# Decoder kernel, two layers: expert slots with one register load and their gates, adding row gathers, the first decay factors from TensorE, folds on both row halves

### What does this kernel compute?

```python
# block 1: 16 heads of 64; W_Q, W_K and W_V, W_O only occur as products per head
q, k, v = W_Q @ x, W_K @ x, W_V @ x;  out = sum_heads W_O @ (softmax(causal(k q) / 8) @ v)
# block 3: 14 routed experts, 2 of them for each token, and 2 shared ones
gates = softmax(xf @ router_w);  top_v, top_i = top_k(gates, 2)
masked = zeros.at[top_i].set(top_v);  masked = masked / (masked.sum(-1) + 1e-9)
routed_out = einsum("end,ne->nd", silu(rms(xf) * rw @ W1) @ W2, masked)
x = layernorm(x + routed_out + shared)
# block 4: 8 heads; b = (q * k).sum(-1) / 8, a = -softplus(x @ W_alpha + bias).sum(-1)
ln = logaddexp(a_t + ln, b_t);  nm, sg = log and sign of (decayed state + exp(b_t) * v_t)
y_t = (sg * exp(nm - ln)).sum(-2);  x = layernorm(x + y @ W_o.T)
```

### Which lines change?

- Slot loop: TensorE loads the expert's weight offset from `tei` once per tile instead of twice; the routed weights stand in two tiles W1E and W2E, and `tei` holds the offset itself; the up-projection of a tile stands ahead of the transpose of the next.
- Gates: all steps of VectorE that compute them stand ahead of the slot loop; one-hot products give the gate of each slot, and ScalarE applies it as the scale of the copy out. The order of the shared experts' work, the ranks and the one-hot products is changed (GATES_EXP, RANKS_AT, HOT_AT).
- Rows back: the gathers add to X by the DMA, first those of one choice, then, when they have landed, those of the other; VectorE's combine is gone. Statistics, norm and transposes of the next chunk stand one tile earlier, and two of the softplus sums stand ahead of the last tile.
- Scans: the factors of batch 0 come from selector products on TensorE and two copies by ScalarE; batches 1 to 7 come by the broadcast as before.
- Head: the folds' weights lie on 128 partitions, and the two folds of a pair use rows 0 to 63 and 64 to 127; the first four stand ahead of the context's products, the other four ahead of the context's statistics; the weights for the first four are loaded first.

```diff
-        w64 = {n: sb("w64" + n, [64, H0, 128], F32, wraw) for n in "qkvo"}
+        w64 = {n: sb("w64" + n, [128, PAIRS, 128], F32, wraw) for n in "qkvo"}
...
-        WE = sb("WE", [128, E0, 2 * HID], F32, sc)
+        WS0 = sb("WSh", [128, E0 - E0R, 2 * HID], F32, sc)
+        W1E = sb("W1E", [128, E0R * HID], F32, sc)
+        W2E = sb("W2E", [128, E0R * HID], F32, sc)
...
-        GATES_EXP = 6
-        RANKS_AT, HOT_AT = 2, (7, 8, 9, 10)
+        GATES_EXP = 9
+        RANKS_AT, HOT_AT = 0, (5, 6, 8, 9)
...
+            for n in "vo":
+                sp.dma_start(w64[n][:, :, :], a["w64" + n]).then_inc(sem("w_vo_in"), 16)
...
-            for g in range(B):
+            for g in range(1, B):
...
-            def rows_back(t):
-                for s in range(2):
-                    pool.indirect_dma_start(out=YG[:, s, t, :], out_offset=None, in_=yrows,
-                                            in_offset=bass.IndirectOffsetOnAxis(ap=pidx[:, s, t:t + 1], axis=0)).then_inc(sem(f"yg_in{t // 4}"), 16)
+            def rows_back(s, c):
+                for t in tiles(c):
+                    pool.indirect_dma_start(out=X[:, t, :], out_offset=None, in_=yrows, compute_op=ALU.add,
+                                            in_offset=bass.IndirectOffsetOnAxis(ap=pidx[:, s, t:t + 1], axis=0)).then_inc(sem(f"y{'ab'[s]}_in{c}"), 16)
 
             pool.wait_ge(sem("pidx_done"), on("pidx_done", 1))
+            pool.wait_ge(sem("shared_added"), on("shared_added", NC_))
             for r in range(RING):
                 pool.wait_ge(sem(f"ys_out{r}"), on(f"ys_out{r}", (NT - r + RING - 1) // RING * 16))
-            for t in range(T):
-                rows_back(t)
-                if t in (5, 9, 13, 15):
-                    ln_factors(pool, 2, (t - 4) // 4 if t < 15 else 3)
+            for c in range(NC_):
+                rows_back(0, c)
+                if c:
+                    ln_factors(pool, 2, c - 1)
+                pool.wait_ge(sem(f"ya_in{c}"), on(f"ya_in{c}", 64))
+                rows_back(1, c)
+            ln_factors(pool, 2, NC_ - 1)
...
+            for n in range(4):
+                fold_high(n)
...
+                if n == GATES_EXP:
+                    act.wait_ge(sem("lg_sub"), 1)
+                    act.activation(Lg[:, :, :], Lg[:, :, :], ACT.Exp).then_inc(sem("lg_exp"), 1)
+            act.wait_ge(sem("gslot_done"), on("gslot_done", 1))
...
-                act.activation(Y[j % RING][:, :], slot_y, ACT.Copy).then_inc(sem("yt_done"), 1)
+                act.activation(Y[j % RING][:, :], slot_y, ACT.Copy, scale=gslot[:, j:j + 1]).then_inc(sem("yt_done"), 1)
...
                     query_and_decay(t)
+                    if t % 4 == 1 and t < T - 4:
+                        ln_norm(act, 2, t // 4 + 1)
                     if t % 4 == 2 and t < T - 4:
-                        ln_norm(act, 2, t // 4 + 1)
-                    if t % 4 == 3 and t < T - 4:
                         ln_hi(act, 2, t // 4 + 1)
...
+            for h in range(2):
+                act.wait_ge(sem("w_bc"), h + 1)
+                act.activation(half(Wb[0], h), FW, ACT.Copy).then_inc(sem("w0_out"), 1)
...
+            for n in range(4):
+                fold_rest(n)
...
-            dve.wait_ge(sem("ctx_act"), CTX_ACT["g2_done"])
-            dve.memset(bank(2, CH, 2), 0.0).then_inc(sem("s_ready"), 1)
...
+            dve.wait_ge(sem("ctx_act"), CTX_ACT["g2_done"])
+            dve.memset(bank(2, CH, 2), 0.0).then_inc(sem("s_ready"), 1)
...
-                done(dve.tensor_tensor(eqJ[:, s, :, :], eqJ[:, s, :, :], bt(tokid[:, :], NT), ALU.mult))
+                done(dve.tensor_tensor(idJ[:, s, :, :], eqJ[:, s, :, :], bt(tokid[:, :], NT), ALU.mult))
...
-            dve.tensor_scalar(tei[:, :], te[:, :], float(E0R - 1), float(E0 - E0R), ALU.min, ALU.add).then_inc(sem("te_done"), 1)
-            dve.wait_ge(sem("tok_ready"), 1)
-            dve.tensor_copy(tok[:, :], SLOT_TOK).then_inc(sem("tok_done"), 1)
-            dve.tensor_copy(pidx[:, :, :], pslot[:, :, :]).then_inc(sem("pidx_done"), 1)
+            dve.tensor_scalar(tei[:, :], te[:, :], float(E0R - 1), float(HID), ALU.min, ALU.mult).then_inc(sem("te_done"), 1)
...
+            for n in range(2):
+                gates_step(n)
+            dve.wait_ge(sem("tok_ready"), 1)
+            dve.tensor_copy(tok[:, :], SLOT_TOK).then_inc(sem("tok_done"), 1)
+            dve.tensor_copy(pidx[:, :, :], pslot[:, :, :]).then_inc(sem("pidx_done"), 1)
+            for n in range(2, 16):
+                gates_step(n)
+            after_last()
+            for s in range(2):
+                dve.tensor_tensor(eqJ[:, s, :, :], eqJ[:, s, :, :], bt(gAB[:, s, :], NT), ALU.mult).then_inc(sem("gated_hot"), 1)
+            dve.wait_ge(sem("gates_ready"), 1)
+            dve.tensor_copy(gslot[:, :], SLOT_GATE).then_inc(sem("gslot_done"), 1)
...
-                if i in (1, 2):
-                    gates_step(i - 1)
-                if 10 <= i < 24:
-                    gates_step(i - 8)
-
-            def combine(c):
-                dve.wait_ge(sem(f"yg_in{c}"), 128)
-                dve.wait_ge(sem("shared_added"), on("shared_added", NC_))
-                after_last()
-                for s in range(2):
-                    for t in tiles(c):
-                        if s:
-                            dve.wait_ge(sem("combined"), on("combined", 8 * c + t % 4 + 1))
-                        dve.scalar_tensor_tensor(X[:, t, :], YG[:, s, t, :], gAB[:, s, t:t + 1], X[:, t, :],
-                                                 ALU.mult, ALU.add).then_inc(sem("combined"), 1)
-                dve.wait_ge(sem("combined"), on("combined", 8 * c + 8))
+
+            def combined_stats(c):
+                dve.wait_ge(sem(f"yb_in{c}"), 64)
                 ln_stats(dve, 2, c)
...
-            combine(0)
+            combined_stats(0)
             ln_lo(dve, 2, 0)
             for t in range(T):
                 p = t % 2
+                if t % 4 == 0 and t < T - 4:
+                    combined_stats(t // 4 + 1)
                 dve.wait_ge(sem("qs_done"), t + 1)
                 dve.wait_ge(sem("dk_ready"), t + 1)
                 dve.tensor_tensor(PR[:, p, :], bank(2 + p), QS[:, p, :], ALU.mult).then_inc(sem("pr_done"), 1)
...
                 dve.tensor_scalar(ZR[:, t, :], bank(6 + p), 0.0, None, ALU.max).then_inc(sem("z_pos"), 1)
                 dve.wait_ge(sem("pr_done"), t + 1)
                 dve.tensor_reduce(ABs[:, 1, t, :], PR[:, p, :].rearrange("p (h d) -> p h d", h=H1), AX.X, ALU.add).then_inc(sem("b_sum"), 1)
-                if t % 4 == 1 and t < T - 4:
-                    combine(t // 4 + 1)
+                if t % 4 == 2 and t < T - 4:
+                    ln_lo(dve, 2, t // 4 + 1)
                 if t % 4 == 3:
-                    if t < T - 4:
-                        ln_lo(dve, 2, t // 4 + 1)
                     signed_values(t // 4)
-            for t in range(0, T, 2):
+                if t == T - 2:
+                    softplus_sums(0, 2)
+                    softplus_sums(2, 4)
+            for t in range(4, T, 2):
...
-                dve.wait_ge(sem(f"decay_in{g % 2}"), g // 2 * 16 + 16)
+                if g:
+                    dve.wait_ge(sem(f"decay_in{g % 2}"), (g + 1) // 2 * 16)
                 for h in range(2):
                     dve.wait_ge(sem("qr_done"), 2 * g + h + 1)
+                    if g == 0:
+                        dve.wait_ge(sem("w0_out"), on("w0_out", h + 1))
...
                 pe.wait_ge(sem("w_vo_in" if n < 4 else "w_qk_in"), 32)
                 if n >= 4:
-                    pe.wait_ge(sem("fold_lo"), n - 3)
+                    pe.wait_ge(sem("fold_lo"), n - 2)
                 l, r = (w64["v"], w64["o"]) if n < 4 else (w64["q"], w64["k"])
                 for h in range(4):
-                    last = pe.matmul(fold_bank(n)[:, h * 128:h * 128 + 128], l[:, n % 4 * 4 + h, :], r[:, n % 4 * 4 + h, :],
-                                     start=True, stop=True)
-                last.then_inc(sem("fold"), 1)
-
-
+                    for m in range(2):
+                        rows, p = slice(m * 64, m * 64 + 64), n % 4 // 2 * 4 + h
+                        last = pe.matmul(fold_bank(n + m)[:, h * 128:h * 128 + 128], l[rows, p, :], r[rows, p, :], start=True, stop=True)
+                        if h == 3:
+                            last.then_inc(sem("fold"), 1)
+
+            for n in (0, 2):
+                fold(n)
             pe.wait_ge(sem("ctx_in"), 64)
...
             def expert_of(j):
-                return pe.value_load(tei[0:1, j:j + 1], min_val=E0 - E0R, max_val=E0 - 1)
-
-            def slot_up(j):
-                e = expert_of(j)
+                return pe.value_load(tei[0:1, j:j + 1], min_val=0, max_val=(E0R - 1) * HID)
+
+            def slot_up(j, e):
                 pe.wait_ge(sem("xt_done"), on("xt_done", j + 1))
                 if j:
                     pe.wait_ge(sem("hs_done"), on("hs_done", j))
```

(107 more changed lines are left out.)

6 lines of the change are left out of this document (1 added, 5 removed).

### Where does the old version spend its time?

One profiled execution on the slowest core, in us unless ns is written; L12 is line 12 of the kernel. 1 busy time (PEld: TensorE's weight loads), 2 busy tenths in 40 slices (PEclk: granted clock), 3 DMA queues, 4 the chain that ended last, 5 costly groups with the idle time before them and its releaser, 6 DMA issues.

```text
span 1149.5 us, 17879 instructions
## 1 busy us (share of the span) xinstructions
PE 964.5 (84%) x5249; PEld 797.5 (69%) x5249; DVE 768.8 (67%) x1970; ACT 580.1 (50%) x1359; POOL 438.3 (38%) x536
## 2 busy tenths in 40 slices
PE   7899999999985998772776178886969999999994
PEld 7899999999963555551554067886656888888883
DVE  2566666666658524431567599962767989988984
ACT  2566666666655423231567144423644555555554
POOL 3365656656564124434526076761460000000002
PEclk9999999999997799996687579896777999999997
DMA  7122323223232002221100243600105665666640
GB/s 218 62 97 97 103 75 103 98 84 109 81 117 85 28 20 57 62 56 42 37 10 1 63 101 75 59 1 1 55 1 156 165 180 160 180 169 175 176 137 36
DMA packets 52833, 101.42 MB, mean 88 GB/s; under 512 B 7201, under 2 KB 27873, under 8 KB 52274
## 3 DMA queue, kind: packets, MB, share of 16 engines
q1 hardware_dynamic: 50322, 95.79, 29.5%
q0 software_dynamic: 2464, 5.05, 1.9%
HBM read 78.40 MB, written 22.41 MB: 88 GB/s over the span
## 4 chain that ended last, share of the span: by engine, by line
PE 40%; POOL 19%; issue 18%; DVE 14%; ACT 4%; DMA 3%; SPq 1%; POOLq 0%; DVEq 0%; ACTq 0%
PE PS L1628 8%; PE PS L1629 8%; PE PS L1630 8%; POOL P L610 7%; POOL WS L619 3%; PE PS L1840 3%; PE PS L1824 3%; POOL WS L615 2%; DMA Wb<-decay 2%; DVE r0b L1443 2%; DVE rb L1456 2%; POOL rs L411 1%; PE PS L1772 1%; PE PS L1778 1%; ACT Xp L418 1%
## 5 line engine op out<-in xcount | busy, mean ns | idle before, releaser
L610 POOL TENSOR_TENSOR P<-P,rl 128x256 f32<-128x256 f32 (+1 forms) x130 | 104.8, 827 | 126.6 <-DVE rl L1112 126.6
L408 POOL TENSOR_SCALAR ms<-mv 128x4 f32<-128x4 f32 x24 | 5.6, 231 | 336.1 <-DVE mv L401 325.9
L1031 ACT ACTIVATE FG<-PS 128x512 f32<-128x512 f32 x120 | 72.0, 600 | 111.0 <-PE PS L1630 111.0
L1105 DVE CUSTOM_DVE_ANT_0 P<-PS,cmask 128x128 f32<-128x128 f32 (+1 forms) x260 | 77.1, 352 | 70.8 <-issue 70.8
L828 ACT ACTIVATE P<-P,mn 128x128 f32<-128x128 f32 (+1 forms) x260 | 114.3, 443 | 2.4 <-DVE mn L1105 2.4
L1628 PE MATMUL PS<-XTh,W 128*128 128x512 f32 x256 | 101.7, 397 | 0.4
L1629 PE MATMUL PS<-XTl,W 128*128 128x512 f32 x256 | 101.1, 395 | 0.0
L1630 PE MATMUL PS<-XTh,W 128*128 128x512 f32 x256 | 101.0, 395 | 0.0
L1698 PE MATMUL PS<-VO,PT 128*128 128x128 f32 x804 | 100.6, 275 | 0.0
L1614 DVE TENSOR_TENSOR FU<-FG,PS 128x512 f32<-128x512 f32 x120 | 82.6, 688 | 25.2 <-PE PS L1630 25.2
L1698 PEld LDWEIGHTS PS<-VO,PT 128*128 128x128 f32 x804 | 95.0, 192 | 0.0
(11 more groups left out here) (423 smaller groups left out, 2658.5 us busy)
## 6 DMA issues: line engine op xcount, KB each, us to landing
GI<-coef SPq DMA_DIRECT2D x60, 256.0 KB, 4.1
GW<-coef SPq DMA_DIRECT2D x60, 256.0 KB, 4.1
w3s<-WS SPq DMA_DIRECT2D x32, 384.0 KB, 2.6
W<-w3s SPq DMA_DIRECT2D x32, 384.0 KB, 3.2
Wb<-decay SPq DMA_DIRECT2D x8, 1024.0 KB, 14.9
WR<-in_w SPq DMA_DIRECT2D x32, 192.0 KB, 2.5
WR<-in_w SPq DMA_DIRECT2D x16, 256.0 KB, 2.8
w12f<-WS SPq DMA_DIRECT2D x16, 256.0 KB, 2.1
```

The costliest lines, as they stand in the source:

```text
L610: last = pool.tensor_tensor(v, v, f, ALU.mult)
L1031: act.activation(FG[:, k % 2, :], bank(4 + k % 2), ACT.Silu).then_inc(sem("fg_done"), 1)
L1105: dve.tensor_tensor_reduce(out=P[:, slot, c:c + w], in0=scores(par, q), in1=cmask[:, 256 - w:256], scale=1.0, scalar=3e38, op0=ALU.add, op ...
```

### What were the times without the change?

| | us |
|---|---|
| median of 3 runs | 1147.33 (1137.47 to 1151.03) |
| the profiled execution: its time | 1151.23 |
| the profiled execution: its span | 1149.5 |

### What was predicted before the run?

It took chains of small waits, not an engine's total, as the bound, with terms acting one after another: -26 + 7 + 3 - 8 - 2 - 19 - 8 = -53, so 1094 us from 1147, range 1072 to 1116 us.

### What happened to the run time?

Change in run time: -3.0%.

The changed kernel takes 1110.95 us (median, 1109.88 to 1115.47), against 1148.38 us for the kernel before (1137.47 to 1151.03): 0.9699 of it, 95% interval 0.963 to 0.9768, or about 37 us less. The profiled execution took 1110.04 us, with a span of 1108.3 us.

The account below looks back on a forecast made before the run.

Parts of the forecast that it names:

- Slot loop: 45 tiles at 2.17 us: the 0.57 us TensorE idles for the xT copy goes, step 1.6 us, about -26 us.
- Gates ahead of the loop: Ahead of the slot loop: 32 matmuls, 3.4 us, with vector steps and the moved exponential, cost about +7 us.
- Rows back: Adding gathers at 0.94 us: first chunk +3 us; combine off the chain, earlier normalisation -8; two softplus sums moved -2.
- way to the other side: Adding gathers at three times 0.94 us (+60), lone register load stalling TensorE (+5 with gates): about 1155 us; slower: chance 0.02.
- First scan: Ahead of the scans: the 22.94 us wait for the decay broadcast shrinks to factors in 4 to 5 us, -19 us.
- Head: Before the first mask at 36.56 us: folds on both row halves, ahead of the context's work, take about half, -8 us.
- Behind the scans: Everything after the scans: nothing changes, 0 us.

### Why the total fell into the range, and which of its steps failed

**The main cause.** The kernel became 37 us faster (0.9699 of the time before, 0.963 to 0.9768), and the largest part is the register load that the slot loop no longer does. That edit alone, in the kernel before, gave 26.8 us (1148.91 to 1122.07 us), and putting the second load back into the changed kernel cost 22.9 us (1110.95 to 1133.84 us). The mean step of the loop follows the number of loads alone: 2.18 and 2.17 us with two, 1.62 and 1.61 us with one. Two further parts gained about 10 us each: the folds and their order in the head of the kernel, 9.9 us between the two traces (first mask at 36.56 us before and 26.66 us after; this part had no run of its own), and the decay factors of batch 0 from TensorE, 12.1 us by a run that undid them. Two parts cost time: computing the gates ahead of the slot loop, 9.4 us in the traces, and the gathers that add, 20.7 us by a run that replaced them with plain ones.

**Slot loop: the size was right by luck, the reason wrong.** The prediction took 0.57 us from each of 45 steps of 2.17 us, 26 us in all, and the loop did lose 26.8 us. It gave as the reason that TensorE waited for the copy of the tile just transposed, and that the new order of transpose and up-projection removed this wait; it named the register load that goes, but gave it no price, though that load made the whole gain. The 0.57 us that it took off were the gap at the load that stays; what went is the other load's 0.34 us and half of that gap, which came to about the same. With the old order put back, and one load kept, the kernel took 1110.09 us, the same as with the new. The profile of the kernel before had named the copy as the releaser of the product:

```profile
457.76 0.29 DVE L1338 COPY xTs<-PS 128x128 f32<-128x128 f32 x1 [0.41 <-PE PS L1814]
...
458.06 0.69 PE L1824 MATMUL PS<-WE,xTs 128*128 x2 [0.34 <-DVE xTs L1338]
```

But the copy only happened to end at that time: by the code the product waits for the copy of the tile before, which had ended a step earlier. The two gaps, 0.57 us ahead of the up-projection and 0.34 us ahead of the down-projection, carried the word "issue", and each stood where a register load stood. In the kernel before, the weight loads of the two projections waited so for 36 us of the 86 us between 440 and 526 us:

```profile
PEld PS L1824 <- issue: 20.7, 37, 0.6
PEld PS L1840 <- issue: 15.3, 39, 0.8
```

(who waited for what: us in total, times, longest), and in the changed kernel for 11.7 us of the 66 us between 432 and 498 us:

```profile
PEld PS L1854 <- issue: 11.4, 39, 0.5
...
PEld PS L1868 <- issue: 0.3, 1, 0.3
```

The granted clock was 0.99 in the first of these stretches and 1.00 in the second, so the clock is not the cause. One load less took 0.6 us from a step, more than its own 0.34 us, because the other load's gap shrank too. The Trainium skill says in "Advanced Engine Details and Errata", section "Sequencer and Instruction Queues", that the sequencer pushes engine instructions into a queue, executes a control instruction in its own code, and can read and queue further engine instructions meanwhile. By that rule a register load can be hidden. Here it was not: gaps of 0.57 and 0.34 us stood at the two loads of a step, and gaps of 0.21 to 0.36 us where one was left. Why the second load also lengthens the first one's gap stays open; how far the sequencer had run ahead was not measured.

**Gates ahead of the loop: forecast +7 us, measured +9.4.** The term was 3.4 us for 32 one-hot products, at 1.72 us for 16, and 3.6 us for vector steps and the moved exponential. A row's "x16" counts instructions, and a float32 product is two of them here: the 16 were 8 products, so the 32 are 64 instructions and 6.9 us at the pace of that row. They took 8.94 us, for the granted clock fell under way from 1.00 to 0.50 (start:end, us, PE busy and instructions, PEld, DVE, ACT, POOL, granted clock, DMA):

```profile
415.00:417.00 2.00, 2.00 (x20) 2.00 (x19) 0.00 (x0) 0.00 (x0) 0.00 (x0) 1.00 0.00 0
...
419.00:421.00 2.00, 2.00 (x12) 2.00 (x11) 0.00 (x0) 0.00 (x0) 0.00 (x0) 0.50 0.00 0
```

In four other traces they took 8.25 to 10.11 us. The vector steps and the exponential cost nothing: the last of them ahead of the products ended at 409.7 us, while TensorE was busy with the shared experts until 413.94 us. So products priced too low and vector steps priced too high made up for each other in part.

**Rows back: forecast -7 us in all, measured +1.6.** The prediction priced the adding gathers like the plain ones, at 0.94 us, and kept a dearer gather for its way to the other side. They took 1.54 us. GpSimd then needed 16.8 us for a chunk of four tiles, and its chain set the pace: the first projection started 8.9 us later after the first gather, not 3, and the norm moved forward and the softplus sums gave 7.3 us, not 10. With plain gathers and VectorE's additions this stretch took 85.4 us, against 103.5 us before the change and 105.1 us after it. So moving the norm and the sums forward, with the gates out of the combine, came with 18 us less here, and the adding form gave it all back. Not all of the 18 us need be the new order: over block 4's projections the granted clock was 0.79 in the kernel before and 0.92 with plain gathers, and this was not told apart. The two softplus sums are seen in the traces, 2.25 us (6 sums in 6.77 us behind the last tile instead of 8 in 9.02 us). The order of the gathers and the wait between the two choices, the other suspect, cost 0.8 us in the medians (1091.03 against 1090.24 us) and 2.1 us on this stretch in the traces. The Trainium skill states in "DMA: Bandwidth & Descriptors", section "SWDGE vs HWDGE vs iDMA", that accumulation during a DMA is done only by transfers issued from GpSimd. In both kernels these gathers stood on GpSimd; no run tried another engine.

**First scan: forecast -19 us, measured -9.7.** The prediction read 22.94 us of broadcast on the chain as the wait of the first scan. The scan of batch 0 had started at 656.42 us, 9.4 us before that row's end at 665.82 us; the row was the transfer of batch 1. What the part could save was VectorE's idle time ahead of batch 0's scan, 10.98 us, and the broadcast of batch 1, issued no earlier than before relative to the factors, then set the next start: VectorE still waited 0.78 us for it. With the broadcast of batch 0 put back the kernel took 1123.06 us, 12.1 us more, of which 10.3 us stand in front of the first scan in the traces.

**Head: forecast -8 us, measured -9.9.** The term said that the folds, on both row halves and ahead of the context's work, take about half. The four later folds took 2.06 us instead of 7.03 us, which is more than the halves gave: a single one of their instructions took 272 ns instead of 417 ns. The four first folds, on both halves too, took 3.69 us at 418 ns each, and that is the half that was forecast (duration of one in ns, min/median/max; before, then after):

```profile
L1639 PE MATMUL PS<-w64k,w64q x32: 417/417/417, 22.2 to 28.8; 64*128 64x128 f32 x32
```

```profile
L1671 PE MATMUL PS<-w64o,w64v x32: 314/418/576, 5.8 to 9.2; 64*128 64x128 f32 x32
...
L1671 PE MATMUL PS<-w64k,w64q x32: 272/272/373, 11.4 to 13.2; 64*128 64x128 f32 x32
```

The context's first products, which the change only moved, went from 421 to 275 ns each as well, and from 3.78 to 2.05 us in all. So part of the 9.9 us is that TensorE ran faster in this stretch; the granted clock reads 1.00 there in both traces, and why it ran faster stays open. The first fold starts at 5.78 us instead of 11.40 us, but TensorE's first product of all at 5.78 instead of 6.33 us, so the new order of the loads let the engine start only 0.55 us earlier. The parts of this change were not told apart by runs.

**Behind the scans: forecast 0, measured -6.2 us in the two spans.** From the scan of batch 1 on the code is the same but for what the scans wait for. The 6.2 us are spread over the stretch: 0.8 us in the first 80 us, 1.6 us in the 38 us behind them, 1.4 us in the context block (783.78 to 821.33 us before, 746.38 to 782.54 us after, at a granted clock of 0.56 before and 0.67 after), 0.2 us in the 79 us behind it and 2.2 us in the last 249.5 us, where the clock was 0.98 before and 0.97 after. So the clock can account for a part at most, and the rest stays open. The medians of the runs differ by 37 us where these two spans differ by 41, so some of it may be the choice of the two executions.

The total came out at 1110.95 us, inside the forecast range of 1072 to 1116 us, but 17 us above the 1094 us of the likeliest case. The sum of the terms was -53 us and the spans differ by 41.2: the scan fell short by 9.3 us, the rows by 8.6 and the gates by 2.4, while the head gave 1.9 us, the slot loop 0.8 and the end 6.2 us more than forecast. That the total fell into the range is owed to its width and to these opposite errors, not to terms that held.

The way to the other side, gathers three times as dear and a register load that stalls as the copy did, was put at about 1155 us. With the prediction's own other terms it adds up to about 1175 us (1147 + 60 + 5 - 8 - 2 - 19 - 8). The adding gathers took 1.6 times 0.94 us and not three times, and one load left the step at 1.61 us.

### What carries over to other kernels?

A gap marked "issue" ahead of an instruction with a register address is the first place to look for the register load, and a loaded value kept in its register for a second use may be worth more than the gap of the load that it saves (0.6 us for a gap of 0.34 us here); before blaming a copy that ends at the right time, check in the code which tile the waiting product uses. A row of a transfer on the chain bounds a gain only if the engine behind it was idle: read the idle time ahead of the consumer, and which of several transfers it needed. Moving an addition into the gathers takes it off one engine and puts it on the one that issues them, so price the new form by its own duration, and ask whether that engine's chain sets the pace.

### What did the runs show of the hardware that was not expected?

An indirect gather of 128 rows of 512 bytes occupied GpSimd for 0.94 us (median of 32) when it copied, and 1.54 us when it added. The software queue of the page shows the same change in packets. First the changed kernel, then the one with plain gathers (packets, MB, share of 16 engines):

```profile
q0 software_dynamic: 6048, 5.05, 3.2%
```

```profile
q0 software_dynamic: 2464, 5.05, 2.4%
```

The bytes are the same; with 45 + 32 gathers the 2464 packets are 32 for each, and the 6048 are 32 for each of the 45 plain ones and 144 for each of the 32 that add. The register loads on TensorE left gaps of 0.33 us and 0.5 to 0.6 us when there were two in a step of 2.17 us, and one gap, mostly of 0.2 to 0.36 us, when there was one in a step of 1.61 us. Products with 64 rows that alternated between the two row halves took 3.69 us for 32 instructions, where 32 instructions on one half took 7.03 us, each of them at 417 to 418 ns; at 272 ns each the alternating ones took 2.06 us.
